# TensorE multiplies ones into an unused bank at four places of the turn from the sequences to the experts

**Trace summary.** The page is one execution under the profiler, slowest core; times in us unless marked ns, Lnnn a source line. Parts: engine busy times, 40 slices in busy tenths (PEclk is TensorE's granted clock), DMA queues, the critical chain, the costliest instruction groups (busy, mean ns, idle before and its releaser), DMA issues.

```text
span 718.7 us, 16924 instructions
## 1 busy us (share of the span) xinstructions
PE 623.5 (87%) x4404; PEld 570.3 (79%) x4405; DVE 522.4 (73%) x1570; ACT 319.7 (44%) x647; POOL 422.1 (59%) x529
## 2 busy tenths in 40 slices
PE   2679999999999899999987664999999969999992
PEld 1668889889887898889876654988898868888892
DVE  8757788878876888888788782766677646766672
ACT  4454455535553555446654521434343323433340
POOL 3211765576656656766567542566766746767765
PEclk9878999989989999999999676999999989999997
DMA  8901422342134223650122217378777558778770
GB/s 255 318 29 52 141 78 86 119 141 100 72 111 141 68 95 118 216 213 34 67 82 90 89 41 273 123 234 253 234 235 238 178 147 252 226 230 256 236 218 14
DMA packets 77916, 109.69 MB, mean 153 GB/s; under 512 B 11495, under 2 KB 54813, under 8 KB 77862
## 3 DMA queue, kind: packets, MB, share of 16 engines
q1 hardware_dynamic: 61990, 66.84, 30.9%
q0 software_dynamic: 15872, 42.24, 15.8%
HBM read 58.37 MB, written 54.85 MB: 158 GB/s over the span
## 4 chain that ended last, share of the span: by engine, by line
PE 44%; issue 16%; POOL 13%; DVE 12%; ACT 9%; DMA 3%; SPq 1%; POOLq 1%; DVEq 0%; ACTq 0%
PE zv L415 15%; PE dn L415 7%; PE tr L409 6%; POOL best_rows L1400 5%; POOL second_rows L1394 5%; PE gu L415 4%; ACT ring L673 3%; PE misc L555 3%; POOL x_c L1385 2%; ACT xn L673 2%; PE cb L415 2%; PE zv L457 2%; PE misc L415 2%; DVE states L1075 2%; PE cb L409 1%
## 5 line engine op out<-in xcount | busy, mean ns | idle before, releaser
L415 PE MATMUL zv<-w_hi,bx 128*128 x640 | 125.9, 299 | 0.0
L457 PE MATMUL zv<-wgd,xT 128*128 128x256 f32 x768 | 113.3, 302 | 0.0
L1464 POOL DMA_INDIRECT sums<-y,target x80 | 78.9, 986 | 51.6 <-DVE y L1280 24.9
L1464 POOL DMA_INDIRECT out<-y,target x80 | 78.9, 986 | 44.9 <-issue 22.0
L457 PEld LDWEIGHTS zv<-wgd,xT 128*128 128x128 f32 x768 | 103.6, 195 | 1.9
L415 PEld LDWEIGHTS zv<-w_hi,bx 128*128 128x128 f32 x640 | 95.8, 194 | 4.6
L409 PE MATMUL tr<-ident,ring 128*128 128x128 f32 x448 | 67.3, 280 | 23.7 <-issue 13.0
L1400 POOL DMA_INDIRECT best_rows<-ring,slot x64 | 72.4, 1131 | 18.8 <-issue 17.3
L1394 POOL DMA_INDIRECT second_rows<-ring x64 | 69.9, 1093 | 21.2 <-issue 16.3
L1264 DVE TENSOR_TENSOR bx<-tr,bx 128x512 fp32r<-128x512 f32 x80 | 55.3, 692 | 37.1 <-ACT bx L837 25.8
L837 ACT ACTIVATE bx<-tr 128x512 fp32r<-128x512 f32 x79 | 47.3, 599 | 76.4 <-PE tr L409 76.3
(11 more groups left out here) (197 smaller groups left out, 1457.4 us busy)
## 6 DMA issues: line engine op xcount, KB each, us to landing
ring<-best_rows SPq DMA_DIRECT2D x80, 258.0 KB
ring<-second_rows SPq DMA_DIRECT2D x80, 130.0 KB
ring<-sums SPq DMA_DIRECT2D x80, 128.0 KB, 2.4
xs<-in_x SPq DMA_DIRECT2D x16, 512.0 KB, 3.8
best_rows<-fill_rows SPq DMA_DIRECT2D x2, 2064.0 KB, 15.9
second_rows<-fill_rows SPq DMA_DIRECT2D x2, 1040.0 KB, 10.8
raw_w<-in_gate_w SPq DMA_DIRECT2D x16, 128.0 KB
raw_w<-in_up_w SPq DMA_DIRECT2D x16, 128.0 KB
```

The lines of the kernel that those rows point to most:

```text
L415: last = pe.matmul(dst, lhs(a, c), rhs(b, c), start=m == 0, stop=m == len(steps) - 1)
L457: end = pe.matmul(two[:, h], xT[a][:, c, rows], wgd[b][:, c, at:at + D], start=False, stop=at == 0 and h == 1 and (a, b, c) == (1, 0, KC - 1))
L1464: pool.indirect_dma_start(out=rows, out_offset=bass.IndirectOffsetOnAxis(ap=target[:, r, h:h + 1], axis=0), in_=y[:, r, h, :], in_offset=N ...
```

**Old kernel.**

| | us |
|---|---|
| three runs, median | 727.12 |
| three runs, lowest and highest | 725.27, 727.82 |
| profiled execution | 720.55 |
| its span, first to last instruction | 718.7 |
| TensorE matmuls busy | 623.5 |
| VectorE busy | 522.4 |
| GpSimd busy | 422.1 |
| ScalarE busy | 319.7 |

**Reference program.**

```
x = x + scan_part(layernorm(x))      # x: 16 sequences of 512 rows of 256
x = x + ffn_part(layernorm(x))

scan_part(u):  a = tanh(u WA'), b = u WB'          # 16 states
               h_t = a_t * h_(t-1) + b_t
               g = sigmoid(u Wg' + bg), dx = u WD' + bD
               return (h WC') * g + dx * (1 - g)

ffn_part(u):   shared = (silu(u sg) * (u su)) sd
               p = softmax(u router_w);  the best 2 of 16 experts per row
               routed = sum over the 2 of p_e * ((silu(u g_e) * (u u_e)) d_e)
               return routed + shared
```

**Change tried.** A new helper of TensorE's block, `keep_running(count)`, waits for the last `gated_ready` (32) and then issues `count` products of a 128 by 128 matrix of ones with the same ones repeated four times (512 columns, bf16) into bank `zv[1]`, each overwriting the one before. No semaphore counts them and nothing reads them. It is called four times: 22 products in half step 15 ahead of the down products, 16 in the same half step behind the eight transposes, 18 in half step 16 ahead of the down products, and 36 ahead of the first pair of the experts. No other engine's instructions change.

```diff
+            def keep_running(count):
+
+                pe.wait_ge(gated_ready, 2 * B)
+                for _ in range(count):
+                    pe.matmul(zv[1][:], ones[:], ones[:, None, :].to_broadcast([P, 4, P]), start=True, stop=True)
+
...
+                if last_back:
+                    keep_running(22)
+                if last:
+                    keep_running(18)
                 if tail:
                     for j in range(J):
                         shared_down_of(k - 1, j)
                 if back:
                     back_transposes(0)
                     back_transposes(1)
+                if last_back:
+                    keep_running(16)
...
+            keep_running(36)
             pe.wait_ge(tab_ready, 2)
             rows_transposed(0, 0, 0)
             eight_pairs(0)
```

**Estimate beforehand.** The prediction saw TensorE's clock halved after waits, with VectorE's `act_s`, table and `ring` on the path and GpSimd next. 720.55 - 3.5 - 0 - 0.4 = 716.65 us profiled; median 727.12 - 3.9 = 723.2 us, 8-in-10 range 719.8 to 727.7.

**Outcome.** New time over old: 0.9941, so faster.

The changed kernel took 721.95 us in the median (717.23 to 724.53, 18 runs), the kernel before, timed in turn with it, 725.40 us (723.53 to 727.82, 18 runs). The ratio is 0.9941, 95% interval [0.9923, 0.9960]: about 4.3 us faster, between 2.9 and 5.6. Carried onto the 727.12 us that the prediction started from, that is 722.8 us; 723.2 was forecast. The profiled executions differ by less, 717.98 against 720.55 us.

What follows compares the result with a forecast made beforehand.

Steps and rivals of the forecast that it cites:

- The pace of the fills: Each 512-column product of a fill was taken to last 0.24 us, from 256-column matmuls of 0.12 us each.
- First fill: Ahead of half step 15's down products: ends 0.9 us early; `dn` and `cb` take 2.88 instead of 4.32 us, 1.44 gained.
- Second fill: Between transposes and router in half step 15: 3.8 us of fill fit a 4.2 us wait, up to 3.28 us gained.
- the lower of the two cases: The clock falls again behind the router; only the router's own 1.4 us are gained, `dn` and `cb` stay slow.
- the higher case: The clock stays up behind the router: router, `dn` and `cb` take 4.59 instead of 7.87 us, 3.28 gained.
- GpSimd's `odds` as the cap: VectorE's `odds` needs GpSimd's, done about 411.9 us at the earliest, which caps the first two fills' gain at 3.5 us.
- Third fill: Ahead of half step 16's down products: 2.07 us less there, counted as 0 because `ring`'s addition stands behind VectorE's table.
- Fourth fill: Ahead of the experts: clock falls again but rises sooner after dense work starts; 0.4 us gained, bounds -0.3 and +2.25.
- (a): Rival: the fourth fill holds the clock up to the experts, adding 2.25 - 0.4 us of gain: 721.4 us; chance 0.12.
- (b): Rival: ones times ones don't keep the clock up, so fills run half slow, 3.5 us later: 730.6 us; chance 0.10.
- (c): Rival: two more GpSimd sends lengthened beside VectorE's `w_lo`, 0.93 us each, leave 2.0 us gained: 725.1 us; chance 0.18.
- The sum: Gains of 3.5, 0 and 0.4 us, 3.9 in all, taken off the median of 727.12 us: 723.2 us.

**Why the prediction came out right, and where it did not.**

**The pace of the fills.** 0.24 us per product was taken from the earlier trace rows and 0.216 measured. The Trainium skill's section on the issue gap (TensorE: Matmul & The Clock Gate, "Back-to-back issue gap"), cited in the prediction, gave a warm product of this width 0.216 us by its formula; the trace agrees. No step hung on the difference, since every fill ended before its release either way.

**First fill: right.** `dn` was released by `innerT` at the same place (6.59 and 6.60 us), and `dn` with `cb` took 2.98 us where 2.88 were forecast. That is 1.33 gained of 1.44; the kernel with this fill alone shows the same.

**Second fill: the lower of the two cases came about in this profile.** The wait kept its 4.2 us, the router became fast and the clock fell behind it, as the earlier trace rows had suggested. In single profiles with 16 products here, and so 0.75 us of wait left, the clock fell behind the router in three kernels and held in two. With 19 and no wait left it held in all five. Ten single profiles hint that the wait matters there, and don't settle it. The forecast left this open with both bounds, and it could: GpSimd's `odds` takes away what the higher case gives.

**GpSimd's `odds` as the cap: right in kind, and the term of the sum that was mis-sized.** The prediction put it at 3.5 us; 3.0 were measured, with the clock down (22.01 us) as with the clock up (21.97). In the changed kernel itself TensorE, with the clock down, brought the same 3.0 us, so that the cap took nothing away there. That the two agree is chance; only the kernels with the clock up show GpSimd's `odds` as what holds VectorE. VectorE's `odds` had been expected 411.95 - 390.40 = 21.55 us behind the mark. The missing 0.46 have two parts. GpSimd's last send ends 0.23 later against the mark (411.75 - 390.87 = 20.88 instead of 411.05 - 390.40 = 20.65). And its three small steps take 1.10 us from there (411.75 to 412.85), where I had counted 0.85. The two kernels that run `odds` sooner show that this place decides, and that it can't be moved past a send for nothing.

**Third fill: right at 0.** `dn` starts fast (1.70 us), but the addition to `ring` stays behind VectorE's table (the chain goes from the table straight into `ring` L1001 x2). The kernel with the last two fills alone gains nothing.

**Fourth fill: the clock fell again, as forecast.** It fell at 438.1 us, 3.1 behind the fill's end, and rose at 445.0, 4.3 behind the first products at 440.75. Before, it rose at 447.8, which is 4.8 behind the same products at 442.96; the 4.5 of the prediction are counted from 443.3, where its stretch begins. So the clock rose some 0.6 us sooner, where 0.7 were forecast, and half of that fits the 0.29 us by which the rest became shorter. But that rest differs by 2.2 us from profile to profile, so a gain of this size can't be told from none.

**The rivals.** (a) did not happen with 36 products. Where the fill was long enough, the clock did hold, but the rows landed later and no time was gained. Nothing is to be seen of its price of 1.85 us either: from the first products to the end those two kernels took 274.71 and 275.45 us, the other eleven 274.4 to 276.6. (b) is refuted by every clock of 1.00 inside a fill. (c) is there in part: one of the four last sends lasts 1.75 us beside VectorE's `w_lo`, as one had lasted 1.52 before, and the 2.94 us gained when the first of them starts are 2.67 at the last. That is 0.3 us and not 1.9, since before already paid most of it. The kernel with the split moved shows the mechanism at its full price of 0.9 us for one send.

**The sum.** 3.9 us were forecast; the profiled pair has 2.57, the medians 3.45, the ratio 4.3 [2.9, 5.6]. The hit on the time is thus partly luck: by the steps as measured it would have been 2.7 up to the first products and 3.0 with the 0.29 behind them, at the low end of that interval. What the rest is remains open. From run to run one and the same kernel differs by 4 to 9 us, and in the profiles here the mark itself lies anywhere from 390.4 to 396.3 us; the clock falls at other places of the loop in each.

**What to carry to other kernels.**

Idle work on TensorE pays where three things hold: the clock falls in the wait, the work behind the wait is on the path, and the fill ends before the release; here two of the four places had all three. Before it is built, look for the engine that is late next: half of what the second fill could give was taken by GpSimd's queue, and moving one small operation past a send there, kept clear of VectorE, took 1.2 us off the turn, where the last two fills took nothing. VectorE's split, laid over GpSimd's last sends, made one send 0.6 to 1.1 us longer in each of the ten profiles that have it there; look for such an overlap wherever the sends set the end.

**What the runs showed of the hardware that I had not expected.**

- Transposes of the identity held the granted clock at 1.00 just as products of ones did: 44 in 4.97 us, and 2.98 us for the products behind them.
- The lengthening goes both ways: the third or second of GpSimd's last four sends took 1.52 to 2.05 us instead of 0.96 beside VectorE's `w_lo` and ended 0.84 or 0.85 us behind the end of `w_lo` in ten of ten profiles, and VectorE's `place` from 0.28 to 2.19 us beside a send and `innerT`.
- With the same 0.75 us of wait and the same router behind it, the clock fell in three profiles and held in two; with no wait it held in five of five.
- The last `best_rows` send landed after 2.8 to 3.4 us in eleven profiles, and after 3.7 and 3.9 us in the two kernels with the longest fourth fill; the cause is open.
